# A fused recurrence and sparse-expert block: logits read five chunks ahead, routing in five early pieces, LayerNorm bias on GpSimd

### What does this kernel compute?

```python
xn = layernorm(x)
hidden, gate = split(xn @ W_hg)                 # 256 + 256
z = sigmoid(gate); v = (relu(hidden) + 0.5) * z
h[t] = (1 - z[t]) * h[t-1] + v[t]               # along 256 tokens
s = h @ W_out
p, e = top_k(softmax(xn @ Wr), 2)               # 16 experts
shared = (silu(xn @ Sg) * (xn @ Su)) @ Sd
routed = sum over e of p[e] * (silu(xn @ Wg[e]) * (xn @ Wu[e])) @ Wd[e]   # F = 64
out = x + s * silu(routed + shared)
```

### Which lines change?

Chunks' logits are now made up to five ahead: iterations 0 to 3 read two chunks each, iterations 4 to 10 one. Both chunks of an iteration share one copy of their logits. The routing of the first group is in five batches, one in each of iterations 1 to 5 (it was three batches, iterations 2 to 7); its keys are in iteration 6 (was 8), together with its probabilities (was 9), its positions in 7 and 8 (was 9 and 10). The second group's probabilities are in iteration 12 and its positions in 13 (both were 15). The LayerNorm bias is two instructions of GpSimd in place of one of VectorE. VectorE writes about half of the blank rows. Two scratch tiles share memory with others, and one activation with Silu is issued before the loop.

```diff
-XB = 4
+XB = 6
-    BATCHES = [(0, 16), (16, 32), (32, 40), (40, 56), (56, 64)]
+    BATCHES = [(0, 12), (12, 20), (20, 28), (28, 36), (36, 40), (40, 56), (56, 64)]
-        eq = sb("eq", [P, TB, E])
-        lg2 = sb("lg2", [P, TB, E])
+        eq = moved.rearrange("p l t -> p (l t)")[:, 0:TB * E].rearrange("p (t e) -> p t e", e=E)
+        lg2 = ptmp.rearrange("p l t -> p (l t)")[:, 0:TB * E].rearrange("p (t e) -> p t e", e=E)
-        READ = {0: [1, 2], 1: [3], 2: [4, 5]} | {i: [i + 3] for i in range(3, NCH - 3)}
-        STATS = {-1: [3], 0: [4, 5], 1: [6, 7], 2: [8], 3: [9, 10], 4: [11, 12], 5: [13], 6: [14, 15]}
+        BLANK_BY_DVE = SLOTS // 8
+        READ = {i: [2 * i + 1, 2 * i + 2] for i in range(4)} | {i: [i + 5] for i in range(4, NCH - 5)}
+        STATS = {i: [2 * i + 5, 2 * i + 6] for i in range(-1, 5)} | {5: [15]}
...
 # GpSimd, rstd_of(c)
                 nc.gpsimd.tensor_tensor(var_eps[:, :], meanvar[:, k, :, 1], eps[:, :], ALU.add).then_inc(s_ve, 1)
-                pool.wait_ge(s_ve, c + 1)
+                nc.gpsimd.tensor_tensor(minus_mean[:, :], meanvar[:, k, :, 0], minus_one[:, :], ALU.mult).then_inc(s_ve, 1)
+                pool.wait_ge(s_ve, 2 * (c + 1))
                 nc.gpsimd.tensor_tensor(xrow[:, c * TT:(c + 1) * TT, RSTD], var_eps[:, :], minus_half[:, :], ALU.pow)\
                   .then_inc(s_rstd, 1)
+                pool.wait_ge(s_rstd, c + 1)
+                rows = xrow[:, c * TT:(c + 1) * TT]
+                nc.gpsimd.tensor_tensor(rows[:, :, NBIAS], minus_mean[:, :], rows[:, :, RSTD], ALU.mult).then_inc(s_nb, 1)
...
-            nc.gpsimd.memset(blank[:, :, 0:TOKEN], 0.0).then_inc(s_blank, 1)
+            nc.gpsimd.memset(blank[:, BLANK_BY_DVE:, 0:TOKEN], 0.0).then_inc(s_blank, 1)
...
 # ScalarE
+            act.wait_ge(s_const, 1)
+            nc.scalar.activation(silu_s[:, 0:TT], minus_half[:, :], ACT.Silu)
...
-                if i == 7:
+                if i == 5:
                     exponentials(0)
-                if i == 13:
+                if i == 11:
                     exponentials(1)
 # VectorE
-            def ln_bias(c):
...
-            def copy_logits(c):
+            def copy_logits(chunks):
+                a, b = chunks[0], chunks[-1] + 1
+                dve.wait_ge(s_lg, b)
...
+            nc.vector.memset(blank[:, 0:BLANK_BY_DVE, 0:TOKEN], 0.0).then_inc(s_blank, 1)
             for i in range(NCH):
-                if i == 2: route_top(0)
-                if i == 3: route_second(0)
-                if i == 5: route_top(1)
-                if i == 6: route_second(1)
-                if i == 7: route_top(2); route_second(2); shift_logits(0)
-                if i == 8: route_keys(0); count_keys(0)
-                if i == 9: key_bases(0); positions(0, 0)
-                if i == 10: positions(0, 1)
-                if i == 11: tile_keys(0); route_top(3)
-                if i == 12: route_second(3)
-                if i == 13: route_top(4); route_second(4); shift_logits(1)
-                if i == 14: route_keys(1); count_keys(1)
+                if 1 <= i <= 5: route_top(i - 1); route_second(i - 1)
+                if i == 5: shift_logits(0)
+                if i == 6: route_keys(0); count_keys(0)
+                if i == 7: key_bases(0); positions(0, 0)
+                if i == 8: positions(0, 1)
+                if i == 9: tile_keys(0); route_top(5)
+                if i == 10: route_second(5)
+                if i == 11: route_top(6); route_second(6); shift_logits(1)
+                if i == 12: route_keys(1); count_keys(1)
+                if i == 13: key_bases(1); positions(1, 0)
+                if i == 14: tile_keys(1)
...
-                if i == 9:
+                if i == 6:
                     probabilities(0)
                 shared_gated(i)
-                if i == 15:
-                    key_bases(1); positions(1, 0)
+                if i == 12:
                     probabilities(1)
-                    tile_keys(1)
 # TensorE
-                if i == 8:
+                if i == 6:
                     prefix(0, 0)
-                if i == 9:
+                if i == 7:
                     prefix(0, 1)
-                if i == 14:
+                if i == 12:
                     prefix(1, 0)
```

More of the change, by code:

```diff
@@ L113, in recurrent_moe_block @@
         minus_half = sb("minus_half", [P, TT])
+        minus_one = sb("minus_one", [P, TT])
         arena = sb("arena", [P, OWN_LINES * LINE + NT * ROW])
@@ L135, in recurrent_moe_block @@
         var_eps = sb("var_eps", [P, TT])
+        minus_mean = sb("minus_mean", [P, TT])
         rec = sb("rec", [P, 5 * NH * CT])
@@ L220, in recurrent_moe_block @@
         block = ctx.enter_context(nc.Block())
-        CONSTS = 16
+        CONSTS = 17
         OFF_HG, OFF_S = E, E + 4 * P
@@ L226, in recurrent_moe_block @@
         FIRST_TILES = FREE_CHUNKS * TT
-        READ = {0: [1, 2], 1: [3], 2: [4, 5]} | {i: [i + 3] for i in range(3, NCH - 3)}
-        STATS = {-1: [3], 0: [4, 5], 1: [6, 7], 2: [8], 3: [9, 10], 4: [11, 12], 5: [13], 6: [14, 15]}
+        BLANK_BY_DVE = SLOTS // 8
+        blank = arena[:, 0:SLOTS // 4 * ROW].rearrange("p (n w) -> p n w", w=ROW)
+        READ = {i: [2 * i + 1, 2 * i + 2] for i in range(4)} | {i: [i + 5] for i in range(4, NCH - 5)}
+        STATS = {i: [2 * i + 5, 2 * i + 6] for i in range(-1, 5)} | {5: [15]}
         def read(i):
@@ L253, in _ @@
                 load_x(c)
-            sp.wait_ge(s_blank, 2)
+            sp.wait_ge(s_blank, 3)
             for q in range(4):
@@ L272, in _ @@
             nc.gpsimd.memset(eps[:, :], 1e-5).then_inc(s_const, 1)
+            nc.gpsimd.memset(minus_one[:, :], -1.0).then_inc(s_const, 1)
             nc.gpsimd.memset(ident[:, :], 0.0).then_inc(s_const0, 1)
@@ L285, in rstd_of @@
                     pool.wait_ge(s_rstd, c)
+                    pool.wait_ge(s_nb, c)
                 nc.gpsimd.tensor_tensor(var_eps[:, :], meanvar[:, k, :, 1], eps[:, :], ALU.add).then_inc(s_ve, 1)
-                pool.wait_ge(s_ve, c + 1)
+                nc.gpsimd.tensor_tensor(minus_mean[:, :], meanvar[:, k, :, 0], minus_one[:, :], ALU.mult).then_inc(s_ve, 1)
+                pool.wait_ge(s_ve, 2 * (c + 1))
                 nc.gpsimd.tensor_tensor(xrow[:, c * TT:(c + 1) * TT, RSTD], var_eps[:, :], minus_half[:, :], ALU.pow)\
                   .then_inc(s_rstd, 1)
-            pool.wait_ge(s_const, 2)
+                pool.wait_ge(s_rstd, c + 1)
+                rows = xrow[:, c * TT:(c + 1) * TT]
+                nc.gpsimd.tensor_tensor(rows[:, :, NBIAS], minus_mean[:, :], rows[:, :, RSTD], ALU.mult).then_inc(s_nb, 1)
+            pool.wait_ge(s_const, 3)
             rstd_of(0)
@@ L314, in _ @@
               .then_inc(s_const, 1)
-            blank = arena[:, 0:SLOTS // 4 * ROW].rearrange("p (n w) -> p n w", w=ROW)
-            nc.gpsimd.memset(blank[:, :, 0:TOKEN], 0.0).then_inc(s_blank, 1)
+            nc.gpsimd.memset(blank[:, BLANK_BY_DVE:, 0:TOKEN], 0.0).then_inc(s_blank, 1)
             nc.gpsimd.iota(blank[:, :, TOKEN:].bitcast(U32), [[0, SLOTS // 4], [0, ROW - TOKEN]], base=T, channel_multiplier=0)\
@@ L515, in ln_stats @@
                 last.then_inc(s_mv, 1)
-            def ln_bias(c):
[L518 to L523, removed]
-            def copy_logits(c):
-                dve.wait_ge(s_lg, c + 1)
-                nc.vector.tensor_copy(lg[:, c * TT:(c + 1) * TT].rearrange("p t e -> p (t e)"), p_lg[:, 0:TT * E])\
-                  .then_inc(s_lgc, 1)
+            def copy_logits(chunks):
+                a, b = chunks[0], chunks[-1] + 1
+                dve.wait_ge(s_lg, b)
+                nc.vector.tensor_copy(lg[:, a * TT:b * TT].rearrange("p t e -> p (t e)"), p_lg[:, 0:(b - a) * TT * E])\
+                  .then_inc(s_lgc, b - a)
             def rec_scan(c, j):
@@ L803, in out_rows @@
                 nc.vector.tensor_tensor(rows[:, :, X], rows[:, :, X], rows[:, :, SHARED], ALU.add).then_inc(s_o, 1)
-            for c in [0] + read(0):
+            nc.vector.memset(blank[:, 0:BLANK_BY_DVE, 0:TOKEN], 0.0).then_inc(s_blank, 1)
+            for c in [0] + read(0) + STATS[-1]:
                 ln_stats(c)
[L807 to L810, removed]
+            copy_logits([0])
             dve.wait_ge(s_const, CONSTS)
             for i in range(NCH):
[L813 to L816, removed]
+                if 1 <= i <= 5:
+                    route_top(i - 1)
+                    route_second(i - 1)
                 if i == 5:
-                    route_top(1)
+                    shift_logits(0)
                 if i == 6:
[L820 to L824, removed]
-                if i == 8:
                     route_keys(0)
                     count_keys(0)
-                if i == 9:
+                if i == 7:
                     key_bases(0)
                     positions(0, 0)
+                if i == 8:
+                    positions(0, 1)
+                if i == 9:
+                    tile_keys(0)
+                    route_top(5)
```

(53 more changed lines are left out.)

### What does the profiler show before the change?

How to read it: one execution, slowest core, us unless ns; L and a number is a source line. 1 busy time by engine, 2 the same in 40 slices (tenths; PEclk the granted TensorE clock), 3 DMA queues, 4 the chain that set the end, 5 groups by cost and what they waited for, 6 DMA issues and landing times.

```text
span 377.6 us, 5994 instructions
## 1 busy us (share of the span) xinstructions
PE 305.8 (81%) x1532; PEld 199.0 (53%) x1532; DVE 248.8 (66%) x636; ACT 243.1 (64%) x518; POOL 194.8 (52%) x210
## 2 busy tenths in 40 slices
PE   0779899999989999993009993899999999999810
PEld 0446566666656666652004762566656656666510
DVE  2476778899999977979003662576776776776720
ACT  1876888888998886881015671667667667667410
POOL 3982124130003752766763757775565565665670
PEclk9998999999999999998556999699999999999965
DMA  8979996920000329223369425665545545420000
GB/s 245 262 336 391 442 440 237 428 104 1 1 2 11 138 109 336 86 106 149 128 198 405 165 109 172 219 220 162 147 147 163 162 129 158 142 67 27 16 1 0
DMA packets 27983, 63.82 MB, mean 169 GB/s; under 512 B 3701, under 2 KB 22784, under 8 KB 27056
## 3 DMA queue, kind: packets, MB, share of 16 engines
q1 hardware_dynamic: 20880, 45.78, 34.8%
q0 software_dynamic: 6784, 17.06, 12.2%
q10 hardware_dynamic: 288, 0.60, 0.5%
HBM read 29.52 MB, written 35.21 MB: 171 GB/s over the span
## 4 chain that ended last, share of the span: by engine, by line
PE 52%; POOL 16%; DMA 9%; issue 8%; ACT 6%; DVE 5%; POOLq 0%; SPq 0%; ACTq 0%
PE p_u L981 18%; PE p_u L908 10%; POOL slots L322 10%; PE p_s L1006 10%; DMA slots<-arena,pos 6%; PE p_sh L993 4%; PE p_s L919 4%; PE p_xt L957 2%; DMA arena<-slots 2%; PE p_sh L928 2%; POOL arena L316 2%; PE p_lg L889 2%; POOL out L328 2%; DVE rec L779 1%; ACT arena L436 1%
## 5 line engine op out<-in xcount | busy, mean ns | idle before, releaser
L328 POOL DMA_INDIRECT out<-arena x84 | 89.3, 1063 | 47.8 <-DVE arena L803 31.4
L908 PE MATMUL p_u<-xT,w_front 128*128 128x512 f32 x192 | 94.2, 616 | 0.8 <-ACT xT L392 0.7
L322 POOL DMA_INDIRECT slots<-arena,pos x64 | 66.9, 1045 | 41.6 <-DMA slots<-arena,pos 23.8
L981 PE MATMUL p_u<-arena 128*128 x168 | 83.4, 620 | 0.0
L779 DVE TENSOR_TENSOR rec<-p_u,rec 128x512 f32<-128x512 f32 x42 | 29.0, 692 | 71.7 <-ACT rec L450 67.0
L1006 PEld LDWEIGHTS p_s<-arena,rec 128*128 128x128 f32 x336 | 41.7, 193 | 34.5 <-issue 34.5
L436 ACT ACTIVATE arena<-arena 128x128 f32<-128x128 f32 x84 | 36.4, 481 | 30.5 <-DMA arena<-slots 30.5
L1006 PE MATMUL p_s<-arena,rec 128*128 x336 | 48.2, 287 | 3.0 <-DVE arena L794 1.4
L908 PEld LDWEIGHTS p_u<-xT,w_front 128*128 128x128 f32 x192 | 34.0, 196 | 27.5 <-issue 26.1
L957 PE MATMUL p_xt<-ident,arena 128*128 128x128 f32 x84 | 17.2, 288 | 32.2 <-ACT arena L436 29.9
L981 PEld LDWEIGHTS p_u<-arena 128*128 128x128 f32 x168 | 30.1, 200 | 21.7 <-issue 21.7
(11 more groups left out here) (124 smaller groups left out, 450.6 us busy)
## 6 DMA issues: line engine op xcount, KB each, us to landing
slots<-arena SPq DMA_DIRECT2D x4, 4116.0 KB, 27.1
arena<-slots SPq DMA_DIRECT2D x42, 392.0 KB, 3.3
arena<-in_W_lines SPq DMA_DIRECT2D x2, 2688.0 KB, 11.8
arena<-in_x SPq DMA_DIRECT2D x16, 256.0 KB, 5.3
arena<-in_W_lines SPq DMA_DIRECT2D x1, 2304.0 KB, 9.5
out<-arena POOLq DMA_INDIRECT x84, 2.4
slots<-arena,pos POOLq DMA_INDIRECT x64
w_front<-in_W_front ACTq DMA_DIRECT2D x1, 392.0 KB, 3.6
```

Of the source, the lines that this page charges most:

```text
L322: pool.indirect_dma_start(slots, index, xrow[:, t], None).then_inc(signal, 16)
L328: pool.indirect_dma_start(out, index, xg[:, n % RX, h, X], None, bounds_check=T - 1, oob_is_err=False)\
L908: nc.tensor.matmul(p_u[:, n % 4], w_front[:, UPS[q]:UPS[q] + P], xT[:, c % XB], start=True, stop=True)\
L981: last = nc.tensor.matmul(p_u[:, n % 2 * 2 + h], xsT[:, n % 2, h * P:(h + 1) * P], w_lines[:, bass.DynSlice(line_at[2 * n + h], 4 * P)], s ...
```

### How long did it take before?

| What | Value |
|---|---|
| median of 3 runs | 379.81 us (379.62 to 379.94) |
| the profiled execution's own time | 379.33 us |
| its span | 377.6 us |
| PE busy | 305.8 us, 81% |
| DVE busy | 248.8 us, 66% |
| ACT busy | 243.1 us, 64% |
| POOL busy | 194.8 us, 52% |
| mean granted TensorE clock | 0.929 |

### What happened to the run time?

Faster: a run takes 5.7% less time than it did.

| | before | after |
|---|---|---|
| median | 379.72 us (379.57 to 379.94) | 359.03 us (356.36 to 362.77) |
| profiled execution, its span | 379.33 us, 377.6 us | 358.64 us, 356.8 us |
| mean granted TensorE clock | 0.929 | 0.961 |
| PE, DVE, ACT, POOL busy (us) | 305.8, 248.8, 243.1, 194.8 | 309.2, 253.0, 242.8, 207.7 |

The change made the kernel faster: the ratio is 0.9431 (95% interval 0.9379 to 0.9484). The run of 362.77 us, over 1.5% above the fastest of its kernel, counts as slow and is left out of the ratio, though not of the median. No engine has less work except ScalarE, by 0.3 us. The time came out of waiting: in the profiled executions TensorE stood still for 71.8 us before and for 47.6 us after.

A forecast was written before the change was run, and what follows sets the result against it. The prediction took TensorE to set the front loop's period and GpSimd's dispatch queue to set the end. Dispatch starting 22 us earlier gave 379.8 - 22 = 358 us, range 354 to 364.

The forecast's parts named there:

- Start of dispatch near 98 us, the positions coming last: GpSimd's dispatch queue: first dispatch 22 us earlier, near 98 us, after positions some 6 us into iteration 7.
- The dispatches keep their pace: Group 0's dispatches and drains: again 71.5 us as before, so slots are read near 170 us instead of 192.15.
- TensorE's front work ends near 172 us in both kernels: End of the front loop on TensorE: near 172 us before and after the change.
- VectorE's added work: Routing on VectorE: more small instructions add about 2 us, mostly hidden.
- Pair 0 near 176 us: TensorE's first gate/up matmul: near 176 us, where it came at 199.19 us before.
- The pair that needs the second group near 216 us instead of 237.9: Pair 10 on TensorE, which needs the second group's dispatches: near 216 us instead of 237.9.
- ScalarE's double reads lose 4 us early: Iterations reading two chunks: cost ScalarE about 11 us instead of 8.5, some 4 us lost early.
- Halving the blank memset returns about 3 us: Blank rows' memset of 6.90 us: halving it returns about 3 us.
- The sum, 379.8 - 22 = 358: Whole kernel: 379.8 us less the 22 us earlier start of dispatch gives 358 us.
- The way to a slower end: all sixteen iterations at 11 us: Front loop: ScalarE or VectorE sets 11 us iterations, front ends near 204 us, total 388 us; slower given 0.02.

### Why was the prediction right, and where it was not?

The prediction was 358 us, and 359.03 us were measured. The main cause was as forecast: the indirect dispatches of rows to the slots start earlier, and all that hangs on them moves along. The first dispatch moved from 120.63 to 99.86 us, the last from 230.40 to 210.06, the span by 20.8 us. With the first group's probabilities alone put back to iteration 9 the kernel took 382.62 us, so the whole gain went; with the bias, the halved blank rows and the early Silu alone it took 378.97 us against 379.63 for the kernel before, no difference. In the kernel before, the same probabilities moved by one iteration alone, from 9 to 8, gave 376.17 us.

Point by point:

- *Start of dispatch near 98 us, the positions coming last.* It was 99.86 us, released by the positions. It is 1.9 us late, as much as the front's first five intervals lengthened. That the probabilities move by three iterations but the positions by two was the right thing to look at: GpSimd still stood 5.7 us for the positions after the weights were done.
- *The dispatches keep their pace.* They did. From the first to the last it was 109.8 us before and 110.2 us after.
- *TensorE's front work ends near 172 us in both kernels.* This step failed. It ended at 172.8 us before and at 182.3 after. By the distances between the down projections, the first five intervals cost 1.9 us more, the next five 3.5, the last five 4.2. The prediction counted ScalarE's double reads, which fall in the first part, at 4 us; it took VectorE's added work as mostly hidden. The bursts of VectorE, keys, probabilities and positions in adjoining iterations, made TensorE wait 2.2 us near 91 us and 3.4 us near 163 (the waits that ended with VectorE's copy of the logits and with its product), and a wait of 2.0 us near 103, for which the profile names nothing, ended 0.1 us behind another such copy. After the wait near 163 TensorE ran slow: 16 down matmuls took 3.62 us, where they take 1.95 at full clock. Two runs bear this out. With the second group's probabilities, positions and tile keys an iteration later, the last five intervals were 39.6 us instead of 43.6 (39.4 before the change). With the first group's probabilities back in iteration 9, the middle five were 50.5 us instead of 52.3 (48.8 before).
- *Pair 0 near 176 us.* It came at 185.9 us, for the same reason, and no longer waited for dispatched rows.
- *The pair that needs the second group near 216 us instead of 237.9.* It was 217.4 us (it is pair 9, as TensorE transposes pair 10 ahead of it). This is why the miss of 10 us at pair 0 cost almost nothing. Pairs 0 to 8 ran into the wait for the last dispatch all the same; a late start only used up that wait, which had been 7.2 us and was 0.8.
- *ScalarE's double reads lose 4 us early.* Too much: the first five intervals, which hold all four iterations with double reads, cost 1.9 us. The 8.5 us that the prediction gave a usual iteration of ScalarE stands in no row; 31.61 us busy in 37.00 make 7.8 us in an iteration of 9.2.
- *Halving the blank memset returns about 3 us.* Not shown. GpSimd's memset fell from 6.9 to 3.7 us, but the small parts together gave a ratio of 0.999 (0.9948 to 1.0032).
- *The sum, 379.8 - 22 = 358.* It holds the earlier dispatches alone. The terms of 4 us lost, 3 returned and 2 mostly hidden are named beside it and not added. That they could be left out is partly luck: the front lost 9.5 us, and the time did not show it only because TensorE still had a wait of 7.2 us before pair 9 to use up, besides the 22.8 us before pair 0.
- *The way to a slower end: all sixteen iterations at 11 us.* It did not come: they took 9.8 us on average, 9.2 before.

That the longer front is hidden was tested. With the second group's probabilities, positions and tile keys an iteration later, pair 0 started 6.3 us earlier (3.2 of them because that execution's front began earlier), TensorE then idled 9.0 us before pair 9, and the time was 361.17 us, no gain. With that edit and the weights' third load cut from 2304 KB to 64 KB, which leaves out the weights of the six last lines, the dispatches took 107.0 us from the first to the last instead of 115.2, and the time fell to 354.66 us (a ratio to the kernel before of 0.9298 instead of 0.9489, the intervals apart). The cut load alone in the changed kernel gave 355.15 us, a ratio of 0.9344 against 0.9431, whose intervals overlap: its dispatches took 108.5 us instead of 110.2, and most of the 4.5 us by which its last dispatch came earlier was an earlier front. In eight profiled executions the end follows the last dispatch by 146.6 to 148.1 us. So the dispatches set the end after the change too, with TensorE's own work close behind: it was only 0.8 us early at pair 9. By that one execution faster dispatches alone would gain about 0.8 us there before TensorE's own work counts, an estimate.

The chain of waits read alone would have misled here. After the change it gives GpSimd 3% and runs through the front. It leaves GpSimd's queue at a dispatch at 204.8 us for an instruction of VectorE that computes output rows. The code of the dispatches has no wait for those rows; that link is an inference from events that fell together. The 0.8 us wait of TensorE for landed rows before pair 9 was the better witness. When the front was made shorter, that wait grew to 9.0 us and the time did not fall.

What stays open: how the 3.5 us of the middle iterations divide between VectorE's bursts and TensorE's lower clock behind them (from 91 to 121 us the granted clock was 0.94, and 1.00 before the change), and what a front without either would give once the dispatches are faster. The changed kernel's times without the highest lie 3.1 us apart (356.36 to 359.43), those of the kernel before 0.4 us in the same comparison. The spread is not the change's own, though: measured again, 18 of 19 runs of the kernel before lie between 378.33 and 382.80 us. In the profiled executions of the eight kernels the first down projection starts anywhere from 28.7 to 34.3 us, and the distance from there to the first dispatch is 68.0 us in all four that have the changed schedule of the first group. A part of the spread is thus there before the loop is under way, and it passes to the end; it was not traced further.

### What carries over to other kernels?

Where a serial queue of indirect transfers feeds the second half of a kernel, find the value that its first entry waits for, and move that value's computation forward, even if this lengthens the loop that it sits in: here 20 us earlier dispatches outweighed a front that ended 9.5 us later. A join of two streams should be priced at each place where they meet (here pair 0 and pair 9), since a delay at the first is free if there is a wait at the second. Look also for what runs beside the queue's transfers: the load of weights made the dispatches wait 7.6 us before the change, 6.5 after it, and 2.4 once it was cut. And test a chain of waits that suddenly names another engine before believing it.

### What did the runs show of the hardware?

- TensorE's clock after a wait. After 9.0 us idle before pair 9, four gate/up matmuls took 3.62 us; after 0.8 us idle the same four took 1.90 us, a granted clock of 1.2 against 2.4 GHz. So a wait on dispatched rows costs more than its own length: 1.7 us in these matmuls, of which about 0.9 us reached the end (147.6 against 146.7 us from the last dispatch). The Trainium skill, "TensorE: Matmul & The Clock Gate", section "What's actually happening", says that the throttled state is the default and activity releases it; the traces agree: behind the 9.0 us the next pair's four matmuls took 1.88 us again.
- A load on another queue slowed the dispatches. With 2304 KB of weights in flight from SyncE's queue, GpSimd's wait for its own transfers was 6.5 us in the changed kernel and 7.0 to 8.9 us in the other five kernels with the whole load. It was 2.4 us in both kernels with 64 KB. The Trainium skill, "DMA: Bandwidth & Descriptors", section "Issuing engines are not separate DMA queues", says that transfers of all issuing engines run on the same 16 DMA engines and interleave; that agrees with these waits.
- A mean can hide two durations. With the bias on GpSimd, the mean of the addition on 128x4 elements ahead of the power rose from 324 to 528 ns. Most of these additions took 0.20 us in both kernels (11 of 16 before, 9 of 16 after); after the change six took 1.02 us. Short spans on GpSimd are rough in the profile, and why some are long was not traced. The bias, the halved blank rows and the early Silu together gave a ratio of 0.999.
